# Attention in float32: joining the maxima of two key halves on GpSimd, and two groups of transposes placed apart

### What does this kernel compute?

```python
def reference(x, Wq, Wk, Wv, W1, b1, W2, b2):          # x: [8, 1024, 256] float32
    xn = layernorm(x)                                   # over the last axis, eps 1e-05
    q, k, v = (xn @ W.T for W in (Wq, Wk, Wv))          # 16 heads of 16
    energy = einsum('bqhd,bkhd->bhqk', q, k)            # [8, 16, 1024, 1024]
    attn = softmax(energy / 16, axis=-1)
    att = einsum('bhqk,bkhd->bqhd', attn, v)
    h = relu(xn @ ternary(W1).T + b1)                   # 1024 wide
    return x + att + h @ ternary(W2).T + b2
```

### What was edited?

The join of the two halves moves from DVE (one reduce) to POOL (subtract, clamp at zero, add), behind the normalizing of the output of the pair before; POOL's order changes so that this normalizing and a store of the output come ahead of the join. The transposes of output and of column maxima, which stood together behind the first product group of step 4, are parted: output behind the first product group of step 2, columns behind the second product group of step 4. The ring of maxima banks skips a bank twice instead of two at once; each stretch with a borrowed bank has three banks left. ACT's two copies follow: that of the output in step 2, that of the rows in step 5. DVE's reciprocal moves from step 5 to step 3.

```diff
--- before.py
+++ after.py
@@ -53,7 +53,8 @@
 LAG = 2
 VCOLS = ((0, 344), (344, BANK), (0, 176), (176, BANK))
 VB = 3 * STEPS // 2
-FIRST = 3
+COLS_AT = 6
+OUT_AT = 27
 LOADS = 9 * 16
 EARLY_LOADS = 8 * 16
 EARLY_PAIRS = 2
@@ -786,6 +787,7 @@
         rec = sb("rec", [P, 2 * NT])
         mneg = sb("max_neg", [2 * NT, P])
         turned = sb("turned", [P, 2 * NT, VC])
+        above = sb("max_above", [P, 2 * NT])
         on = sb("o_norm", [P, 2 * NT, HD])
 
         stacks_set = sem("stacks_set")
@@ -803,6 +805,7 @@
         rec_ready = sem("rec_ready")
         rows_copied = sem("rows_copied")
         out_copied = sem("out_copied")
+        above_ready = sem("above_ready")
         o_normed = sem("o_normed")
         y_added = sem("y_added")
         y_stored = sem("y_stored")
@@ -822,17 +825,17 @@
         def score_bank(j, s):
             return ring(j, s, SCORE_START)[0]
 
-        def max_bank(j, i):
-
-            return (2 * (j - 1) + (i if i < FIRST else i + 2)) % 4
+        def max_bank(j, n):
+
+            return (2 * j + n + (n >= COLS_AT) + (n >= OUT_AT)) % 4
 
         def cols_bank(j):
 
-            return (2 * (j + 1) + FIRST) % 4
+            return (2 * (j + 2) + COLS_AT) % 4
 
         def out_bank(j):
 
-            return (2 * (j + 1) + FIRST + 1) % 4
+            return (2 * (j + 1) + OUT_AT + 1) % 4
 
         def products_done(t):
 
@@ -892,6 +895,20 @@
             for r in range(EARLY_PAIRS, UN):
                 nc.gpsimd.memset(ks[r][:].bitcast(F32), 1.0).then_inc(stacks_set, 1)
 
+            def join(n):
+
+                halves = joined(mpart, n % 2)
+                part = above[:].rearrange("p (a n) -> p a n", a=2)
+                pool.wait_ge(maxima_taken, SLOTS * n - 2 * AHEAD)
+                nc.gpsimd.tensor_tensor(part, halves[:, :, :, 1], halves[:, :, :, 0],
+                                        ALU.subtract).then_inc(above_ready, 1)
+                pool.wait_ge(above_ready, 2 * n - 1)
+                nc.gpsimd.tensor_scalar(above[:], above[:], 0.0, None, ALU.max).then_inc(above_ready, 1)
+                pool.wait_ge(above_ready, 2 * n)
+                pool.wait_ge(cols_turned, n)
+                nc.gpsimd.tensor_tensor(mcol[:].rearrange("p (a n) -> p a n", a=2), halves[:, :, :, 0], part,
+                                        ALU.add).then_inc(cols_ready, 1)
+
             def rows(n):
 
                 pool.wait_ge(rows_copied, n)
@@ -907,11 +924,10 @@
                 nc.gpsimd.tensor_tensor(on[:], turned[:, :, 0:HD], rec[:].unsqueeze(2).broadcast_to([P, 2 * NT, HD]),
                                         ALU.mult).then_inc(o_normed, 1)
 
+            join(1)
             rows(1)
             for n in range(PAIRS):
                 b, g, j = n // (2 * UN), n // UN % 2, n % UN
-                if n + 2 < PAIRS:
-                    rows(n + 2)
                 norm_o(n)
 
                 pool.wait_ge(o_normed, n + 1)
@@ -922,6 +938,9 @@
                     pool.wait_ge(y_added, n + 1)
                     pool.dma_start(out[b, :, g * P:(g + 1) * P].rearrange("(t p) c -> p t c", p=P),
                                    Y[:, 2 * b + g]).then_inc(y_stored, 16)
+                if n + 2 < PAIRS:
+                    join(n + 2)
+                    rows(n + 2)
 
             pool.wait_ge(y_stored, 16 * NIT)
 
@@ -962,15 +981,18 @@
                         if t == LAG and not (first and j == 0):
 
                             copy_o(it, j - 1)
-                        if t != TURN:
-                            exps(it, j, t, range(4))
-                        else:
+                        if t == LAG:
                             exps(it, j, t, range(3))
-                            if not (last and j == UN - 1):
-                                copy_rows(it, j + 1)
                             if not (first and j == 0):
                                 copy_turned(it, j - 1)
                             exps(it, j, t, range(3, 4))
+                        elif t == TURN + 1:
+                            exps(it, j, t, range(2))
+                            if not (last and j == UN - 1):
+                                copy_rows(it, j + 1)
+                            exps(it, j, t, range(2, 4))
+                        else:
+                            exps(it, j, t, range(4))
 
             looped(act, NIT, {UN, UN * SLOTS, UN * VB, 32 * UN}, body)
             copy_o(NIT - 1, UN - 1)
@@ -981,19 +1003,15 @@
 
             def maxima(it, j, i):
 
+                if i == 0:
+
+                    waitp(dve, cols_ready, it, j, 1, -1)
                 for n in (2 * i, 2 * i + 1):
                     s = n ^ 1
                     waitp(dve, maxima_mm, it, j, SLOTS, n + 1 - 2 * EARLY_TWOS)
                     nc.vector.tensor_reduce(mpart[:, j % 2, s:s + 1], mx[:, max_bank(j, n), :], AX_X,
                                             ALU.max).then_inc(maxima_taken, 1)
 
-            def join(it, j):
-
-                waitp(dve, maxima_taken, it, j, SLOTS, -2 * AHEAD)
-                waitp(dve, cols_turned, it, j, 1, 0)
-                nc.vector.tensor_reduce(mcol[:].rearrange("p (a n) -> p a n", a=2), joined(mpart, j % 2), AX_X,
-                                        ALU.max).then_inc(cols_ready, 1)
-
             def reciprocal(it, j):
 
                 waitp(dve, out_copied, it, j, 1, 1)
@@ -1007,16 +1025,13 @@
                     for t in range(STEPS):
                         ahead, g = lead(t)
                         maxing = not (last and j + ahead >= UN)
-                        more = not (last and j == UN - 1)
-                        if t == TURN and more:
-                            join(it, j + 1)
                         if first and j == 0 and t < LEAD:
                             for i in catch_up(t):
                                 maxima(it, 1, i)
                         elif maxing:
                             maxima(it, j + ahead, 2 * g)
                             maxima(it, j + ahead, 2 * g + 1)
-                        if t == TURN + 1 and not (first and j == 0):
+                        if t == LAG + 1 and not (first and j == 0):
                             reciprocal(it, j - 1)
 
             looped(dve, NIT, {UN, UN * SLOTS}, body)
@@ -1030,12 +1045,12 @@
                 if n == 0 and not (isinstance(it, int) and UN * it + j < EARLY_PAIRS):
 
                     wait(pe, loaded[r], it, LOADS, LOADS * (j // UN + 1) - (EARLY_LOADS if r < EARLY_PAIRS else 0))
-                if n == FIRST + 2:
-                    waitp(pe, rows_copied, it, j - 2, 1, 1)
-                elif n == FIRST + 3:
-                    waitp(pe, out_copied, it, j - 2, 1, 0)
+                if n == COLS_AT + 3:
+                    waitp(pe, rows_copied, it, j, 1, -1)
+                elif n == OUT_AT + 3:
+                    waitp(pe, out_copied, it, j, 1, -1)
                 else:
-                    before = n - 2 if n in (FIRST, FIRST + 1) else n - 4
+                    before = n - 3 if n in range(COLS_AT, COLS_AT + 3) or n in range(OUT_AT, OUT_AT + 3) else n - 4
                     waitp(pe, maxima_taken, it, j, SLOTS, before + 1 - 2 * EARLY_TWOS)
                 max_matmul(nc, mx[:, max_bank(j, n), :], qs[r], ks[r], n ^ 1).then_inc(maxima_mm, 1)
 
@@ -1072,30 +1087,26 @@
                                               stop=(t == STEPS - 1), skip_group_check=True)
                 mm.then_inc(pv_mm, 1)
 
-            def turn_cols(it, j):
-
+            def turn_cols(it, j, last):
+
+                if not (last and j == UN - 1):
+                    waitp(pe, maxima_taken, it, j + 1, SLOTS, COLS_AT - 3 - 2 * EARLY_TWOS)
                 waitp(pe, cols_ready, it, j, 1, 1)
                 nc.tensor.transpose(mx[0:2 * NT, cols_bank(j - 1), 0:P], mcol[:],
                                     ident[:]).then_inc(cols_turned, 1)
 
             def turn_o(it, j):
 
+                if isinstance(it, int) and UN * it + j + 2 >= PAIRS:
+                    pe.wait_ge(maxima_taken, SLOTS * (PAIRS - 1) - 2 * AHEAD)
+                    waitp(pe, out_copied, it, j, 1, 0)
+                else:
+                    waitp(pe, maxima_taken, it, j + 2, SLOTS, OUT_AT - 3 - 2 * EARLY_TWOS)
                 waitp(pe, o_copied, it, j, 1, 1)
                 for n in range(4):
                     mm = nc.tensor.transpose(mx[:, out_bank(j + 1), n * P:(n + 1) * P],
                                              osb[:, n * P:(n + 1) * P], ident[:])
                 mm.then_inc(o_turned, 1)
-
-            def turns(it, j, first, last):
-
-                if not (last and j == UN - 1):
-                    turn_cols(it, j + 1)
-                if last and j + 2 >= UN:
-                    waitp(pe, out_copied, it, j, 1, -1)
-                else:
-                    waitp(pe, maxima_taken, it, j, SLOTS, SLOTS + FIRST - 2 - 2 * AHEAD)
-                if not (first and j == 0):
-                    turn_o(it, j - 1)
 
             def maxima_of(j, t, first, last):
```

(7 more changed lines are left out.)

### What does the profiler show before the change?

One profiled execution on the slowest core, in us unless ns is written; L12 is line 12 of the kernel. 1 busy time (PEld: TensorE's weight loads), 2 busy tenths in 40 slices (PEclk: granted clock), 3 DMA queues, 4 the chain that ended last, 5 costly groups with the idle time before them and its releaser, 6 DMA issues.

```text
span 1735.1 us, 44670 instructions
## 1 busy us (share of the span) xinstructions
PE 1692.8 (98%) x15044; PEld 928.3 (54%) x15044; DVE 1519.9 (88%) x2770; ACT 1377.8 (79%) x2683; POOL 202.0 (12%) x346
## 2 busy tenths in 40 slices
PE   5999999989999999999999999999999999999998
PEld 5899888867444444444444444444444444444443
DVE  7655666566899999999999999999999999999991
ACT  5655665554688888888888888888888889888887
POOL 2111011100011010111101011101011110111011
PEclk9999999999899999999999999999999999999999
DMA  4344434443211111212112121112121111212110
GB/s 153 109 129 145 130 117 130 136 136 98 67 51 58 45 57 52 64 51 57 57 45 63 56 60 46 57 45 62 56 61 46 57 57 49 67 51 58 45 36 14
DMA packets 79073, 124.54 MB, mean 72 GB/s; under 512 B 11488, under 2 KB 47712, under 8 KB 78944
## 3 DMA queue, kind: packets, MB, share of 16 engines
q1 hardware_dynamic: 76640, 114.21, 22.4%
q0 software_dynamic: 2304, 8.39, 1.6%
HBM read 70.65 MB, written 50.86 MB: 70 GB/s over the span
## 4 chain that ended last, share of the span: by engine, by line
PE 74%; ACT 1%; issue 0%; POOL 0%; ACTq 0%; DVE 0%
PE ps_out L1070 31%; PE ps_scores L1050 22%; PE ps_maxima L177 17%; PE ps_maxima L1085 2%; PE ps_maxima L1078 1%; ACT probs L936 1%; POOL out L923 0%; POOL Y L919 0%; POOL o_norm L907 0%; ACT o_t L957 0%; ACTq L100 0%; ACT turned L950 0%; DVE rec L1001 0%
## 5 line engine op out<-in xcount | busy, mean ns | idle before, releaser
L987 DVE TENSOR_REDUCE max_halves<-ps_maxima 128x1 f32<-128x512 f32 x2008 | 1224.5, 680 | 15.9 <-PE ps_maxima L177 9.1
L936 ACT ACTIVATE probs<-ps_scores 128x512 f32<-128x512 f32 x2048 | 1078.5, 599 | 146.0 <-PE ps_scores L1050 140.5
L1050 PE MATMUL ps_scores<-q_stack,k_stack 50*128 50x512 f32 x2048 | 729.3, 443 | 9.4 <-ACT probs L936 8.2
L177 PE MATMUL ps_maxima<-k_stack,q_stack 48*128 48x512 f32 x2008 | 676.7, 442 | 0.0
L1070 PE MATMUL ps_out<-probs,v_tile 128*17 128x344 f32 (+3 forms) x8192 | 593.6, 385 | 0.0
L1050 PEld LDWEIGHTS ps_scores<-q_stack,k_stack 50*128 50x128 f32 x2048 | 331.1, 185 | 267.9 <-ACT probs L936 195.5
L177 PEld LDWEIGHTS ps_maxima<-k_stack,q_stack 48*128 48x128 f32 x2008 | 317.2, 186 | 145.4 <-DVE max_halves L987 139.8
L1070 PEld LDWEIGHTS ps_out<-probs,v_tile 128*17 128x17 f32 x8192 | 163.4, 96 | 267.8 <-issue 228.3
L414 ACT ACTIVATE hf<-psA,b1c 128x512 f32<-128x512 f32 x128 | 88.6, 692 | 143.3 <-PE psA L640 142.3
L899 POOL CAST max_hi<-max_neg 16x128 fp32r<-16x128 f32 x63 | 17.6, 280 | 908.2 <-ACT max_neg L943 908.2
L562 DVE TENSOR_TENSOR hl<-hf,hh 128x512 fp32r<-128x512 f32 x128 | 84.1, 686 | 14.2 <-ACT hh L415 13.9
(11 more groups left out here) (84 smaller groups left out, 1009.8 us busy)
## 6 DMA issues: line engine op xcount, KB each, us to landing
qk_parts<-qk_st SPq DMA_DIRECT2D x128, 256.0 KB
q_stack<-qk_parts SPq DMA_DIRECT2D x128, 128.0 KB
k_stack<-qk_parts SPq DMA_DIRECT2D x128, 128.0 KB
v_pairs<-v_st SPq DMA_DIRECT2D x16, 544.0 KB, 6.8
v_tile<-v_pairs SPq DMA_DIRECT2D x64, 136.0 KB
xin<-x SPq DMA_DIRECT2D x16, 512.0 KB, 6.9
q_stack<-qk_parts SPq DMA_DIRECT2D x128, 64.0 KB
k_stack<-qk_parts SPq DMA_DIRECT2D x128, 64.0 KB
```

The source lines that it names most:

```text
L177: return nc.tensor.matmul(bank, q_stack[rows, qt * P:(qt + 1) * P], k_stack[rows, kh * BANK:(kh + 1) * BANK], start=True, stop=True)
L936: nc.scalar.activation(pr[:, t % NP, s, :], sc[:, score_bank(j, 4 * t + s), :], ACT.Exp, scale=1.0 / D ** 0.5).then_inc(probs_ready, 1)
L987: nc.vector.tensor_reduce(mpart[:, j % 2, s:s + 1], mx[:, max_bank(j, n), :], AX_X, ALU.max).then_inc(maxima_taken, 1)
L1050: nc.tensor.matmul(sc[:, score_bank(j, s), :], ks[r][rows, kt * P:(kt + 1) * P], qs[r][rows, qh * BANK:(qh + 1) * BANK], start=True, stop= ...
```

### How fast was the old version?

| what | value |
|---|---|
| time, median of 3 runs | 1735.05 us (1734.02 to 1738.03) |
| the profiled execution's own time | 1736.85 us |
| its span in the profile | 1735.1 us |
| granted TensorE clock, mean | 0.991 |
| busy share of the span | PE 98%, DVE 88%, ACT 79%, POOL 12% |
| one pair of part B, from the joins of maxima at 1016.2 us and, four pairs on, 1096.4 us | 20.05 us |
| chain that ended last | PE 74%, ACT 1%, DVE 0% of the span |

### Faster or slower?

The kernel needs nearly the same time, 0.26% more.

The changed kernel takes 1739.8 us (median of 20 runs, 1733.41 to 1749.55); the kernel before took 1735.75 us (20 runs, 1732.53 to 1738.24). The ratio is 1.0026, interval 1.0015 to 1.0036: slower by 4 us, where 9 us less had been forecast. The spread grew as well, from 6 to 16 us, and it goes with the granted clock of TensorE (its mean over a run, 1 being full speed): the run of 1733.41 us had a mean clock of 0.994, that of 1749.55 us one of 0.981. The profiled execution took 1739.44 us, at 0.987.

What follows compares the result with a forecast made beforehand. The prediction took PE's own order of matmuls to set part B's end, helped by short waits on DVE and ACT. A net 0.15 us a pair over 62 pairs gave 9 us: 1735 - 9 = 1726 us, range 1713 to 1742 us.

Steps and rivals of the forecast that it cites:

- The POOL join is off the path in most pairs.: Part B, POOL's join ahead of PE's column transpose: in most pairs it does not hold up PE; no cost was charged.
- 2.7 us against 3 us for PE: POOL's chain estimated done about 2.7 us after the last maximum, PE at the column transpose some 3 us after it.
- The size of the gain, 0.15 us a pair: Part B, PE: most of a 0.30 us wait behind the transposes goes, perhaps 0.05 returns; net 0.15 us a pair.
- the 0.29 us that DVE gave up: Part B, DVE: maxima around the join start 0.90 us apart where 0.61 is usual, so the join costs 0.29 a pair.
- the upper bound of 18 in the forecast: DVE's relief from the join over some 62 pairs is at most 18 us; PE can take less.
- the parting of the transposes: Output and column transposes together cost PE a 0.30 us wait for DVE; with three banks left, most of it goes.
- the chain ends after PE is at the next pair: POOL's lengthened chain and the later transpose make PE stand 0.2 us in each pair: 12 us more, 1747 us; slower 0.20.

### Why was the prediction wrong?

**The main cause.** POOL issues the store of an output block every fourth pair, and the change put the join of the maxima behind it in POOL's order. The issue takes 0.96 us, with 0.30 us ahead of it and short gaps, and so the join comes 1.34 us later than in an ordinary pair, where PE's column transpose has less than 0.1 us to spare. PE stood 1.16 to 1.30 us in each of 15 pairs, 17.7 us together in the profiled execution. With the store moved behind the join, nothing else changed, the kernel took 1716.18 us instead of 1739.8, and a round of four pairs 78.76 instead of 79.97 us. The wait also makes the clock of TensorE fall now and then; the one fall in the profiled execution cost 4.1 us. The sum of the medians is 1716.2 + 17.7 = 1733.9 us; the 5.9 us that are left to 1739.8 are, by an estimate from that one fall and from the mean clocks of the runs (0.987 against 0.992 with the store moved), one or two falls in an average run. So of the 19.6 us that the kernel gains with the store moved, the waits alone took back 17.7 us: 1733.9 us would still be 1.9 us below the kernel before, and what turned the result to slower are, by this sum, the falls. That a longer wait causes more of them was shown by lengthening it to 2.09 us: 13 falls in one execution instead of one, and 1802.42 us.

**"The POOL join is off the path in most pairs."** This is the step that failed: it priced the pairs that are not "most" at nothing. The chain of reciprocal, normalizing, add and join was sized well: 2.7 us against 3 us for PE had been estimated, and in an ordinary pair POOL was done 2.6 us after the reciprocal began and PE started the transpose 0.23 us after that. But the fourth pair has one POOL instruction more, the store, 0.93 us in the trace before, where it ran after the splitting of the rows and nobody waited. It was in the diff, in the lines directly above the join. 1.2 us in one pair of four is 0.3 us a pair, twice the forecast gain of 0.15.

**The size of the gain, 0.15 us a pair.** The forecast held that PE could take only a part of the 0.29 us that DVE gave up, as the chain of waits ran through PE alone. This term was mis-sized: DVE's relief was worth all of it. With the transposes parted in both kernels, a pair took 19.84 us with the join on DVE and 19.55 with it on POOL, and the time went from 1733.58 to 1716.18 us, 17.4 us against the upper bound of 18 in the forecast. (The second kernel also has its store behind the join; the first has no join on POOL that a store could delay.) DVE was idle only 10.8 us in 1000 ahead of its maxima and was a limit beside PE: its busy time fell by 17.4 us between these two kernels and the span by 18.6. That the chain of waits still named PE alone may be because PE's short waits for DVE lie under the draining of a product group; this is a reading and was not tested. What the forecast credited, the parting of the transposes, gave 0.05 us a pair: the kernel with the join still on DVE and all the rest changed took 1733.58 us against 1736.01. Behind the transposes a load waited 0.17 us where two had waited 0.18 and 0.30 us, but the maxima of step 4 waited 0.38 and 0.26 us for DVE instead. Whether the relief would be worth as much with the transposes together was not tried.

**The clock.** The forecast had no term for it. It is about 6 us of the median by the sum above, and the new spread goes with it (a mean clock of 0.994 in the fastest run, 0.981 in the slowest). Not every fall hangs on this wait: all five profiles have one where part B begins, and it lasted 10 us in one and 17 us in the others, so that a part of the 6 us may be of that kind. How often it is long was not measured.

**The way to a slower kernel, "the chain ends after PE is at the next pair", 0.2 us in each.** The forecast had this as its strongest rival, and its 1747 us is on the side of the measured time, but by the wrong wait. The rows placed for the next pair came late once in the profiled stretch of the changed kernel (1.1 us) and three times in the kernel with the late store (2.2 us together), not in every pair. The wait that came was one step earlier in the same chain, at the column transpose, and in one pair of four.

### What carries over to other kernels?

When work is moved to an engine that looks idle (POOL 12% here), read that engine's instructions in order, over a whole round of the loop and not over one pair: the rare one, here a store every fourth pair, decides whether the moved work is on time. When two engines are both near full, relief of either may be worth its full length, and a chain that names only one of them does not say otherwise. And a wait of the matmul engine can cost more than its length, since the clock may fall after it.

### What was not expected of the hardware?

- From 466 us to 10 us before the end of the span, a stand of PE of 1.17 us ahead of the column transpose was followed in one of 15 cases by some 10 us at the lower clock level, one of 2.09 us in 13 of 15. The kernels without this stand had no fall there, though one had a single stand of 1.10 us for the placed rows and another three of 0.56 to 0.90 us. But where part B begins, a stand of 1.12 us was followed by a fall in five profiles of five. So the length of the stand alone does not decide, and what else does is open. In the two cases shown in the middle of part B PE had been busy all through the stretch of 4 us ahead (1652 to 1656 and 1040 to 1044 us) at the full clock. A fall of 10 us cost 4.0 to 4.1 us here, and not the 5 us that half speed for 10 us would suggest to an engine that never waits. The Trainium skill, page "TensorE: Matmul & The Clock Gate", section "HAM oscillation — how this bites in real kernels", says that idle gaps between bursts of matmuls bring the slower clock back. The traces here agree in the direction; in the kernel of that section every gap did so, here one of 15 or 13 of 15.
- The store's issue keeps POOL for 0.93 us in the kernel before and 0.95 us in the changed one (medians of 16), while the transfer goes on by itself and lands 3.9 and 5.1 us after issue. The Trainium skill, page "Perfetto Trace Analysis", section "DMA Instruction — SWDGE (GPSIMD)", says that GpSimd's own cores write the descriptors and that the interval in the profile is this writing. The traces agree as far as they show it: the next POOL operation begins only when the issue has ended (1658.26 us behind 1657.28 + 0.96).
- Three operations on 128x16 elements, with the waits between them, take POOL 0.88 us (1617.98 to 1618.86 us), where one reduce of 128x32 took DVE 0.19 us; the operations themselves are 0.22 to 0.24 us each.
